# A graph convolution stage: the split of the weighed rows in one go, and the comparison matrices in two pieces

### Which function is being tuned?

```python
deg = segment_sum(concat([edge_weight, ones]), dst_f)
dis = where(deg > 0, rsqrt(deg), 0)
h = x @ W
msgs = (dis[src_f] * ew_f * dis[dst_f])[:, None] * h[src_f]
conv = segment_sum(msgs, dst_f) + b
x = layernorm(x + elu(0.9 * conv + 0.1 * x))
```

### Which lines change?

In the convolution, `third` is computed right after `rest`, before the centring of group b-1 instead of after it. The copy of the next group's numbers and the first five of its nine comparisons are issued after the centring, where `third` was; the last four stay where all nine were. The same instructions are issued, with the same buffers. The other stages call `bands` as before.

```diff
-        def compare_bands(S, numbers):
-            for k in range(WINDOW_TILES):
+        def compare_bands(S, numbers, tiles=range(WINDOW_TILES)):
+            for k in tiles:
...
-            def bands(self, dve, b):
+            def bands(self, dve, b, half=None):
+                tiles = (range(5), range(5, WINDOW_TILES), range(WINDOW_TILES))[2 if half is None else half]
+                if half == 1:
+                    compare_bands(self.S[b.h], self.numbers[b.h], tiles).then_inc(self.s["S"], 1)
+                    return
...
-                compare_bands(self.S[b.h], self.numbers[b.h]).then_inc(self.s["S"], 1)
+                last = compare_bands(self.S[b.h], self.numbers[b.h], tiles)
+                if half is None:
+                    last.then_inc(self.s["S"], 1)
...
                             sums.dve_remainder(dve, b, weighed[b.h])
+                            sums.dve_third(dve, b)
                         if l.exists:
                             centre(l)
-                        if b.exists:
-                            sums.dve_third(dve, b)
+                        if b.at(1).exists:
+                            sums.bands(dve, b.at(1), 0)
                         if l.exists:
                             dve.wait_ge(s["square"], l.g + 1)
                             nc.vector.tensor_reduce(sum_sq[:], square[:], AX.X, ALU.add).then_inc(s["sum_sq"], 1)
                             compare_types(l)
                         if b.at(1).exists:
-                            sums.bands(dve, b.at(1))
+                            sums.bands(dve, b.at(1), 1)
                         if l.exists:
                             scale(l)
```

### What does the profiler show before the change?

How to read it: one execution, slowest core, us unless ns; L and a number is a source line. 1 busy time by engine, 2 the same in 40 slices (tenths; PEclk the granted TensorE clock), 3 DMA queues, 4 the chain that set the end, 5 groups by cost and what they waited for, 6 DMA issues and landing times. The chain is left out here.

```text
span 4034.3 us, 87146 instructions
## 1 busy us (share of the span) xinstructions
PE 2603.3 (65%) x27690; PEld 2054.7 (51%) x27690; DVE 2768.8 (69%) x6543; ACT 1310.4 (32%) x2946; POOL 2817.7 (70%) x2423
## 2 busy tenths in 40 slices
PE   0677777777777674888866777775777776233232
PEld 0555555555555553666645555554555555233232
DVE  3455555555555555556648888886999998688887
ACT  0233333333333332544434444442333333111111
POOL 2477777777777774777767776765777775777775
PEclk9777777777777776999988887887888889565565
DMA  8566666666666665677743444444767775223322
GB/s 311 123 134 135 134 129 137 131 130 128 138 134 131 128 129 98 144 160 161 160 109 96 112 111 104 110 111 131 195 186 192 198 190 159 64 67 72 70 69 58
DMA packets 1022870, 532.46 MB, mean 132 GB/s; under 512 B 720786, under 2 KB 947549, under 8 KB 1021174
## 3 DMA queue, kind: packets, MB, share of 16 engines
q1 hardware_dynamic: 906728, 421.15, 40.8%
q0 software_dynamic: 111456, 83.89, 14.4%
q10 hardware_dynamic: 4622, 26.62, 1.6%
HBM read 318.17 MB, written 213.26 MB: 132 GB/s over the span
## 5 line engine op out<-in xcount | busy, mean ns | idle before, releaser
L2463 POOL DMA_INDIRECT sent_sum<-x_all,m_scat_idx x392 | 646.1, 1648 | 271.3 <-DMA sent_sum<-x_all,m_scat_idx 153.2
L3239 POOL DMA_INDIRECT f_h_rows<-h_t,f_index x441 | 491.1, 1114 | 193.6 <-issue 123.3
L2978 POOL DMA_INDIRECT f_rows<-y_t,f_index x441 | 451.7, 1024 | 164.0 <-issue 123.7
L3498 POOL DMA_INDIRECT f_rows<-z_t,f_index x441 | 441.0, 1000 | 167.3 <-issue 132.3
L2451 POOL DMA_INDIRECT x_all<-in_x,m_idx x392 | 429.5, 1096 | 176.3 <-issue 105.7
L534 PE MATMUL bank<-f_rows,f_S 128*128 128x64 bf16 x1127 | 179.2, 237 | 406.5 <-DVE f_third L2227 378.2
L534 PE MATMUL bank<-f_third,f_S 128*128 128x64 bf16 x3381 | 437.8, 217 | 0.0
L534 PE MATMUL bank<-f_rest,f_S 128*128 128x64 bf16 x3381 | 437.6, 218 | 0.0
L2774 DVE TENSOR_TENSOR x_all<-bank,m_r_parts 128x512 f32<-128x512 f32 x147 | 82.0, 558 | 482.8 <-ACT m_r_parts L2621 482.8
L534 PEld LDWEIGHTS bank<-f_third,f_S 128*128 128x128 bf16 x3381 | 373.3, 114 | 0.0
L534 PEld LDWEIGHTS bank<-f_rest,f_S 128*128 128x128 bf16 x3381 | 372.1, 114 | 0.5
(11 more groups left out here) (293 smaller groups left out, 7767.2 us busy)
## 6 DMA issues: line engine op xcount, KB each, us to landing
f_w_rows<-w_t SPq DMA_DIRECT2D x49, 576.0 KB, 4.7
sent_sum<-x_all ACTq DMA_DIRECT2D x12, 2096.0 KB, 31.7
m_src_row<-in_src_lin SPq DMA_DIRECT2D x49, 512.0 KB, 3.8
w_t<-x_all SPq DMA_DIRECT2D x49, 512.0 KB
f_own<-own_t SPq DMA_DIRECT2D x98, 256.0 KB
h_t<-f_h_out SPq DMA_DIRECT2D x98, 256.0 KB
z_t<-f_z_out SPq DMA_DIRECT2D x98, 256.0 KB
m_in_parts<-parts_t SPq DMA_DIRECT2D x49, 432.0 KB, 4.2
```

What stands on the lines that cost most here:

```text
L2463: pool.indirect_dma_start(sent_sum[k], bass.IndirectOffsetOnAxis(ap=scat_idx[e.h][:, t:t + 1], axis=0), rows_b[e.h][:, t, :], None, comput ...
L2978: pool.indirect_dma_start(in_rows[b.h][:, k, :], None, y1_t, bass.IndirectOffsetOnAxis(ap=sums.index[b.h][:, k:k + 1], axis=0)).then_inc(r ...
L3239: pool.indirect_dma_start(h24_rows[b.h][:, k, :], None, h24_t, bass.IndirectOffsetOnAxis(ap=sums.index[b.h][:, k:k + 1], axis=0)).then_inc ...
L3498: pool.indirect_dma_start(in_rows[b.h][:, k, :], None, z3_halves, bass.IndirectOffsetOnAxis(ap=sums.index[b.h][:, k:k + 1], axis=0)).then_ ...
```

### What were the times without the change?

| what | value |
| --- | --- |
| time before, median of 3 (lowest to highest) | 4039.62 us (4036.85 to 4047.1) |
| the profiled execution's own time | 4036.46 us |
| its span, first to last instruction | 4034.3 us |
| its mean granted TensorE clock | 0.795 |
| busy from 2110 to 2736 us (626 us): DVE | 523.71 us |
| the same: PE, PE's weight loads | 455.73 us, 350.89 us |
| the same: POOL, ACT | 444.81 us, 271.73 us |
| the same: granted clock, share of the DMA engines | 0.83, 0.42 |
| from 2120 to 2720 us: PE's transposes waited for DVE's x_typed | 82.9 us, 45 times |

### What was expected?

VectorE with two waits was taken to set the 12.69 us step, then GpSimd at 11.98 us: 0.71 us less, 48 times, is 34 us, perhaps 30 us after jitter. Predicted: 4010 us, range 3992 to 4028 us.

### Did it help?

Change in run time: -0.65%.

| | before | after |
| --- | --- | --- |
| median (lowest to highest), 13 runs each | 4049.45 us (4032.82 to 4093.32) | 4023.06 us (4016.89 to 4030.37) |
| ratio, 95% interval | | 0.9935 (0.9917 to 0.9952) |
| span of the profiled execution | 4034.3 us | 4021.7 us |
| first gather of this stage to first gather of the next | 2758.6 - 2101.0 = 657.6 us | 2741.9 - 2104.1 = 637.8 us |
| step of the stage, from 48 intervals between weighings | 12.69 us | 12.33 us |

The kernel became faster by 0.65%, about 26 us; the interval allows 19 to 34 us. The stage itself is 19.8 us shorter in the two profiles.

A forecast was written before the change was run, and what follows sets the result against it.

The forecast's parts named there:

- VectorE and its two waits set the step before: Convolution stage: VectorE paces each 12.69 us step, idle long only in waits of 0.91 us (exponential) and 0.59 us (square).
- each wait ends with ScalarE: Convolution, both waits: ScalarE, following TensorE's projection, sets their ends, so 0.75 us and 1.19 us of moved work are nearly free.
- 0.7 us for the first wait and 0.5 to 0.6 us for the second: Convolution step: time VectorE should lose in the exponential's wait and the square's wait, bringing its step to about 11.4 us.
- the step would come to rest on GpSimd: Convolution after the change: GpSimd's gathers end the step at 11.98 us, 0.71 us less than before.
- VectorE at 11.4 us: Convolution: VectorE's own step with both waits filled; it would count if gathers kept their median, giving about 3980 us.
- GpSimd's need, 11.98 us a step: Convolution: nine gathers of 1.026 us, each with 0.305 us of issue, take 11.98 us a step.
- a lengthening of gathers by VectorE's work: Convolution gathers: denser VectorE raises their mean to 1.2 us, step 13.5 us, about 4080 us; chance of slower by over 0.3%: 0.04.
- The prediction's 34 us for the stage: Convolution stage: 0.71 us less per step, 48 times, when GpSimd ends the step at 11.98 us.
- allowance for jitter between the engines: Convolution stage: jitter between VectorE and GpSimd leaves perhaps 30 us of the 34 us gain, 0.7%.

### Why was the prediction right, and which term was off?

**The main cause.** In the kernel before, VectorE with two idle waits for ScalarE set the step of the convolution stage: 42.7 us for the exponential and 27.8 us for the square over 47 steps. The change put work into both; 0.5 us and 2.2 us are left. The step then fell only until GpSimd's nine gathers ended it: from 12.69 to 12.33 us, where nine gathers of 1.059 us with 0.305 us of issue need 12.28 us, and VectorE waits 47.3 us for gathered rows. The stage is 19.8 us shorter in the profiles, and the kernel went from 4049.45 to 4023.06 us, 0.65%.

**That VectorE and its two waits set the step before: right.** With the long operations' second operand read from PSUM, which shortens the gathers from 1.026 to 0.952 us, the kernel before kept a step of 12.52 us, and GpSimd's wait for the index grew from 35.5 us to 60.6 us.

**That each wait ends with ScalarE, which follows TensorE's projection and not VectorE, so that work put there is nearly free: right that it is free, but not that VectorE has no part in the end.** With the third part moved alone, the wait for the square grew to 61.5 us in 45 steps and the step stayed at 12.83 us: the work ahead of a wait does not move its end. But ScalarE computes the exponential right behind its copy of TensorE's transposed rows, and those transposes waited for VectorE's scaled rows of the step before, 82.9 us over 45 waits. So both waits belong to a ring: VectorE scales, TensorE transposes and projects, ScalarE copies and computes, VectorE goes on. In the kernel before, nine of the 44 steps from the fourth to the 47th had transposes of 1.8 to 1.9 us instead of 1.06 us, and they took 13.64 us in the mean, the others 12.55 us; in the kernel after, nine steps with transposes of over 1.7 us took 12.33 us and the others 12.23 us. The change took the pace from this ring and gave it to GpSimd. One consequence was not drawn in the prediction: it added 0.7 us for the first wait and 0.5 to 0.6 us for the second as if each were a gain by itself, but the first part exists only if the second wait is filled as well.

**That the step would come to rest on GpSimd, not on VectorE at 11.4 us: right.** Where the gathers were made shorter, the changed kernel with the operand from PSUM took 11.56 us a step, close to the 11.4 us that were added up for VectorE; it no longer waited for rows (0.6 us). The gathers need 11.32 us there, so both engines are near their limit, and that VectorE alone ends this step is not shown.

**GpSimd's need, 11.98 us a step: too low by 0.30 us.** This is the term that was mis-sized. It took the mean gather of before, 1.026 us, as fixed; after the change it was 1.059 us, nine times a step. The prediction had named a lengthening of gathers by VectorE's work as the way to a slower end, tied to how dense VectorE is. The effect is real, but it is the order that decides: the same instructions in every step gave mean gathers of 1.026 us before, 1.052 us with the third part moved alone, 1.059 us with the whole change and 1.095 us with the comparisons split alone, where VectorE was less dense than in the whole change (444.8 us busy from 2110 to 2640 us against 457.8). The prediction's 34 us for the stage, 30 us after an allowance for jitter between the engines, became 0.37 x 48 = 18 us between the first and the last weighing.

**How much of the hit was luck.** The measured 4023.06 us lies 13 us above the forecast of 4010 us and 5 us inside the slow end of the range. Against the 4039.62 us from which the forecast was worked out it is 17 us less, not 30; the 26 us are counted from a median of 13 runs of the kernel before that is 10 us higher. And about half of the step's gain in the profiles, 0.19 of 0.37 us, is the stretch of eight steps with slow transposes, which the prediction did not know of. Single runs point the same way: the kernel after took 4017.05 us at a mean granted clock of 0.800 over the run and 4022.28 us at 0.792, the kernel before, in a later round, 4024.57 and 4044.05 us at the same two clocks. Whether the low clock comes first or follows from longer waits is not shown.

**What lengthened the gathers after the change.** That two-operand work in SBUF lengthens them is shown: with one operand of the nine long operations of a step (the weighing, `rest`, the third part, the sum with the own rows, the two sums for v, the centring, the two scalings) taken from PSUM, and the order unchanged, the mean gather fell from 1.059 to 0.953 us, the step from 12.33 to 11.56 us, and the changed kernel took 3971.13 us, against 4022.68 us for the kernel before under the same replacement (one execution each). Where the added time arose is read from the timelines, 2120 to 2640 us, and not shown by a run of its own: what gathers took beyond 0.953 us came to 0.66 us a step before and 0.91 us after. Gathers that started beside `rest` had 0.06 us of it before (11 gathers) and 0.24 us after (31), those beside the two scalings 0.13 and 0.25 us, those beside the third part, which was moved, 0.24 and 0.07 us. Before, GpSimd's waits of over 0.35 us, 32.1 us from 2120 to 2720 us, had lain mostly beside `rest` (15.7 us) and the weighing (8.9 us), so few gathers could start there.

### What carries over to other kernels?

When an idle wait of the pacing engine is filled, add up the next engine's whole cycle first, and take its durations as they will be beside the new order, not as they are: its idle time may lie just where it would have been held up. Two waits in a row that are both ended by the same other engine may count once: here, filling the first only lengthened the second. Follow such a wait back through the engines, since the engine that waits may itself be the start of the ring; and look at the steps one by one, since a mean of 12.69 us was 12.50 us and a stretch of 13.66 us. Where GpSimd gathers by index set the pace, the next gain may lie in VectorE operations that read one operand from PSUM, or in work that is not under way when a gather starts. Here it was shown with a constant in PSUM; what it costs to bring the true operands there was not measured.

### What did the runs show of the hardware?

An indirect gather on GpSimd took 0.955 to 0.976 us in the mean when none of the nine long VectorE operations ran at its start, and 1.12 to 1.20 us when one with two SBUF operands did, up to 1.53 us. What is added follows from the end of that operation: the gathers of over 1.05 us that started beside one (95 before, 125 with the third part alone, 145 with the comparisons split alone, 129 after, 2120 to 2640 us) ended 0.82 us after it in the median, nine tenths of them between 0.81 and 0.83 us after it. In the kernel before, the gather's duration correlates at 0.94 with what was left of such an operation 0.05 us ahead of the gather's recorded start, and at 0.19 with what was left 0.2 us after it, so it is the start that matters. The same operations with one operand in PSUM added nothing (0.94 us).

The comparisons lengthen gathers too, by less: gathers with one running 0.05 us ahead of their recorded start took 0.97 to 1.02 us in the mean in the six kernels, and up to 1.22 us. In the changed kernel with the operand from PSUM two gathers that started just ahead of comparisons took 1.63 and 1.66 us. No run here moves or changes the comparisons' operands, so the reason stays open.

The Trainium skill, page "SBUF — State Buffer", section "Who interferes with whom", says that a VectorE instruction with two SBUF inputs contends with a GpSimd instruction that reads SBUF, by an exclusive lock. By that rule the loser waits until the other has ended, and the trace agrees: the lengthened gathers ended a fixed 0.82 us after the operation, and in the changed kernel they took 1.173 us against 0.955 us, and 0.941 us where the second input comes from PSUM. That a gather's read of its index from SBUF is what gets held up would fit the rule and the fact that only its start matters; no run here separates that read from the rest of a gather.
